# The last tile's sum over states: half of it during its scans, the rest by TensorE and VectorE

**Profiler page.** The page is one execution under the profiler, slowest core; times in us unless marked ns, Lnnn a source line. Parts: engine busy times, 40 slices in busy tenths (PEclk is TensorE's granted clock), DMA queues, the critical chain, the costliest instruction groups (busy, mean ns, idle before and its releaser), DMA issues. The chain is left out here.

```text
span 1626.3 us, 19835 instructions
## 1 busy us (share of the span) xinstructions
PE 1208.0 (74%) x5376; PEld 984.1 (61%) x5376; DVE 1393.7 (86%) x2262; ACT 915.5 (56%) x2326; POOL 784.5 (48%) x413
## 2 busy tenths in 40 slices
PE   2462959595959595969595959696967668888886
PEld 1351848484848474847474747484755556777775
DVE  3589999999989998899889989999989751999995
ACT  2856565656656665656565647574746212566563
POOL 0044545454545454545545454555555650455553
PEclk8775979797969796979697979797979779999997
DMA  2233131314141414040404141413231252444410
GB/s 79 52 82 66 59 91 48 92 47 99 40 100 39 111 26 112 27 111 26 112 27 111 30 108 31 107 36 102 39 95 40 71 178 68 147 156 150 139 62 26
DMA packets 80244, 127.69 MB, mean 79 GB/s; under 512 B 22160, under 2 KB 44304, under 8 KB 80144
## 3 DMA queue, kind: packets, MB, share of 16 engines
q1 hardware_dynamic: 80144, 126.67, 28.6%
HBM read 71.04 MB, written 29.62 MB: 62 GB/s over the span
## 5 line engine op out<-in xcount | busy, mean ns | idle before, releaser
L312 POOL TENSOR_TENSOR sb_decay<-sb_decay,sb_c_ring 128x1024 f32<-128x1024 f32 x256 | 599.1, 2356 | 584.5 <-DVE sb_inj L841 581.8
L854 DVE TENSOR_TENSOR_SCAN sb_decay<-sb_decay,dbx 128x1024 f32<-128x1024 f32 x256 | 571.5, 2273 | 13.7
L588 PE MATMUL p_y<-sb_decay,sb_ident 128*128 128x256 f32 x2048 | 495.9, 401 | 25.2 <-ACT sb_yo L421 13.6
L588 PEld LDWEIGHTS p_y<-sb_decay,sb_ident 128*128 128x128 f32 x2048 | 407.0, 202 | 93.8 <-ACT sb_yo L421 18.4
L439 ACT ACTIVATE sb_decay<-sb_dt,sb_a_neg 128x256 f32<-128x256 f32 x1024 | 426.7, 495 | 0.0
L524 PE MATMUL dbx<-sb_bd,sb_stack 48*128 48x256 f32 x1024 | 193.9, 324 | 245.8 <-DVE sb_decay L854 234.5
L524 PEld LDWEIGHTS dbx<-sb_bd,sb_stack 48*128 48x128 f32 x1024 | 150.0, 208 | 296.0 <-DVE sb_decay L854 263.3
L448 ACT ACTIVATE sb_sq<-sb_decay 128x64 f32<-128x64 f32 x256 | 78.8, 308 | 392.7 <-DVE sb_decay L854 391.1
L765 DVE TENSOR_SCALAR sb_decay<-sb_decay 128x1280 f32<-128x1280 f32 (+1 forms) x192 | 175.5, 914 | 27.5 <-ACT sb_decay L439 19.9
L537 PE MATMUL p_a<-sb_xconv,sb_w_dt 128*128 128x256 f32 x256 | 93.5, 528 | 72.8 <-DVE sb_xconv L710 72.8
L537 PEld LDWEIGHTS p_a<-sb_xconv,sb_w_dt 128*128 128x128 f32 x256 | 64.4, 264 | 91.1 <-DVE sb_xconv L710 39.0
(11 more groups left out here) (118 smaller groups left out, 1641.1 us busy)
## 6 DMA issues: line engine op xcount, KB each, us to landing
sb_c_ring<-c_d SPq DMA_DIRECT2D x128, 256.0 KB, 4.0
sb_stack<-sb_stage_hi SPq DMA_DIRECT2D x128, 66.0 KB, 2.5
sb_stack<-sb_stage_lo SPq DMA_DIRECT2D x128, 66.0 KB, 2.4
xc_d<-sb_xconv SPq DMA_DIRECT2D x16, 512.0 KB, 2.6
sb_stack<-sb_stage_hi SPq DMA_DIRECT2D x128, 64.0 KB, 2.3
y_d<-sb_yo SPq DMA_DIRECT2D x16, 512.0 KB, 3.0
sb_decay<-xc_d SPq DMA_DIRECT2D x16, 512.0 KB, 3.7
sb_decay<-y_d SPq DMA_DIRECT2D x16, 512.0 KB, 4.7
```

Source lines behind the costliest of these rows:

```text
L312: pl.tensor_tensor(h, h, cc, ALU.mult).then_inc(s_p, 1)
L588: ins = te.matmul(p_y[:, 0:B * T], ident[:, :], decay[1 - par][:, :, :, m * CH:(m + 1) * CH], start=(n == 0), stop=(n == N - 1))
L854: v.tensor_tensor_scan(hh, hh, dbx[:, b, :], 0.0, ALU.mult, ALU.add).then_inc(s_scan, 1)
```

**Old kernel.**

| what | value |
|---|---|
| median of three runs | 1631.15 us (1626.58, 1631.15, 1632.37) |
| the profiled execution's own time | 1628.12 us |
| its span in the profile | 1626.3 us |
| mean granted TensorE clock | 0.84 of full speed |
| VectorE busy | 1393.7 us, 86% |
| TensorE busy (matmul) | 1208.0 us, 74% |
| ScalarE busy | 915.5 us, 56% |
| GpSimd busy | 784.5 us, 48% |

**Task.**

```python
def step(h, inp):
    xt, dt, bt, ct, t = inp
    dA = jnp.exp(jnp.clip(dt[..., None] * A, -10.0, 0.0))
    dBx = dt[..., None] * bt[:, None, :] * xt[..., None]
    h = dA * h + dBx
    hn = jnp.clip(jnp.linalg.norm(h, axis=-1, keepdims=True), 1e-06, None)
    scale = jnp.where(hn > 10.0, 10.0 / hn, jnp.ones_like(hn))
    h = jnp.where(t % 16 == 15, h * scale, h)
    y = jnp.einsum('bn,ben->be', ct, h) + D_param * xt
    return (h, y)
...
y = selective_scan(x_conv, delta, A, Bm, Cm, D_param)
y = y * jax.nn.silu(z)
out = y @ out_proj_w.T + out_proj_b
```

**Patch.** For the last tile but one, the four sums of y are all taken in chunks 1 to 4 of the last tile. In chunks 5 and 6 TensorE sums the first four chunks of the last tile itself (products of 128 columns), and ScalarE copies them in chunk 7. Behind the last scan VectorE, not GpSimd, makes the products of the last chunk; TensorE then sums chunks 4 to 7 of channel groups 0 and 1, and VectorE those of groups 2 and 3 by reductions.

```diff
--- before.py
+++ after.py
@@ -146,7 +146,7 @@
         s_zero = sem("s_zero")
         s_dbx, s_scan, s_sq, s_n2, s_lg, s_scale = (sem(n) for n in ("s_dbx", "s_scan", "s_sq", "s_n2", "s_lg", "s_scale"))
         s_hs, s_clip, s_r, s_inj, s_p = (sem(n) for n in ("s_hs", "s_clip", "s_r", "s_inj", "s_p"))
-        s_y_ps, s_y, s_yo_st = sem("s_y_ps"), sem("s_y"), sem("s_yo_st")
+        s_y_ps, s_y, s_y_last, s_yo_st = sem("s_y_ps"), sem("s_y"), sem("s_y_last"), sem("s_yo_st")
 
         def pipeline(eng, body, last=None):
 
@@ -254,7 +254,11 @@
                     fill_stack(i + 1, 1)
                     fill_stack(i + 1, 2)
                 if inside(i, -1):
-                    sp.wait_ge(s_y, EG * i)
+                    if isinstance(i, int) and i == NT:
+                        sp.wait_ge(s_y, EG * (NT - 1) + 2)
+                        sp.wait_ge(s_y_last, 4)
+                    else:
+                        sp.wait_ge(s_y, EG * i)
                     sp.dma_start(y_d[bass.ds((i - 1) * P, P), :], yo[:, :, :].rearrange("p e n -> p (e n)")).then_inc(s_yo_st, 16)
                 if inside(i, 1):
                     load_c(i + 1, 0)
@@ -302,10 +306,7 @@
 
                 c, b = s // B, s % B
 
-                if isinstance(i, int) and i == NT - 1 and c == NCH - 1:
-                    pool.wait_ge(s_hs, NCH * i + c + 1)
-                else:
-                    pool.wait_ge(s_r, NCH * i + c + 1)
+                pool.wait_ge(s_r, NCH * i + c + 1)
                 pool.wait_ge(s_c[b][(c // 2) % 2], 16 * (2 * i + c // 4 + 1))
                 h = decay[par][:, b, c, :].rearrange("p (e n) -> p e n", e=EG)
                 cc = c_ring[:, b, c % 4, :].rearrange("p (o n) -> p o n", o=1).broadcast_to([P, EG, N * CH])
@@ -323,7 +324,7 @@
             def body(i, par):
                 for s in range(SLOTS):
                     if s < B:
-                        if inside(i, -1):
+                        if inside(i, -1) and not (isinstance(i, int) and i == NT):
                             weigh(i - 1, 1 - par, SLOTS - B + s)
                     elif inside(i, 0):
                         weigh(i, par, s - B)
@@ -458,7 +459,18 @@
                         decays(s - FIRST, 0)
                         decays(s - FIRST, 1)
 
+                def move_last(half, groups):
+
+                    act.wait_ge(s_y_ps, EG * (NT - 1) + half + 1)
+                    act.wait_ge(s_yo_st, 16 * (NT - 1))
+                    sc.activation(yo[:, 0:groups, :].rearrange("p e (b c t) -> p e b c t", b=B, c=NCH)[:, :, :, 4 * half:4 * half + 4, :].rearrange("p e b c t -> p e b (c t)"),
+                                  p_y[:, 0:groups * 128].rearrange("p (e b n) -> p e b n", e=groups, b=B), ACT.Copy).then_inc(s_y, 1)
+
                 old, now, soon = inside(i, -1), inside(i, 1), inside(i, 2)
+                final = isinstance(i, int) and i == NT - 1
+                if isinstance(i, int) and i == NT:
+                    move_last(1, 2)
+                    old = False
                 for c in range(NCH):
                     if inside(i, 0):
                         squares(B * c)
@@ -473,8 +485,12 @@
                             softplus(0)
                     if c == 1 and now:
                         softplus(1)
-                    if old and c in (1, 3, 5, 6):
+                    if final and 1 <= c <= EG:
+                        move_y(c - 1)
+                    elif old and not final and c in (1, 3, 5, 6):
                         move_y((1, 3, 5, 6).index(c))
+                    if final and c == 7:
+                        move_last(0, EG)
                     if c == 2 and soon:
                         move_xnt()
                     if c == 2 and now:
@@ -590,10 +606,38 @@
                     if hi == N:
                         ins.then_inc(s_y_ps, 1)
 
+                def gather_last(half, e):
+
+                    if half == 0 and e == 0:
+                        pe.wait_ge(s_p, SLOTS * (NT - 1) + SLOTS // 2)
+                        pe.wait_ge(s_y, EG * (NT - 1))
+                    if half == 1 and e == 0:
+                        pe.wait_ge(s_p, SLOTS * NT)
+                        pe.wait_ge(s_y, EG * (NT - 1) + 1)
+                    for n in range(N):
+                        m = e * N + n
+                        ins = te.matmul(p_y[:, e * 128:(e + 1) * 128], ident[:, :],
+                                        decay[(NT - 1) % 2][:, :, 4 * half:4 * half + 4, m * CH:(m + 1) * CH],
+                                        start=(n == 0), stop=(n == N - 1))
+                    if e == (1 if half else EG - 1):
+                        ins.then_inc(s_y_ps, 1)
+
                 old, now, soon = inside(i, -1), inside(i, 1), inside(i, 2)
+                if isinstance(i, int) and i == NT:
+                    gather_last(1, 0)
+                    gather_last(1, 1)
+                    old = False
+                final = isinstance(i, int) and i == NT - 1
+                if final:
+                    old = False
                 for c in range(NCH):
                     if inside(i, 0):
                         make_dbx(i, par, B * c + 1)
+                    if final and 1 <= c <= EG:
+                        gather_y(c - 1, 0, N)
+                    if final and c in (5, 6):
+                        gather_last(0, 2 * c - 10)
+                        gather_last(0, 2 * c - 9)
                     if c == 0 and now:
                         dt_proj(0)
                         dt_proj(1)
@@ -764,6 +808,23 @@
                     a = decay[par][:, :, :, PART[k] * CH:PART[k + 1] * CH].rearrange("p b c m -> p (b c) m")
                     v.tensor_scalar(a, a, EXP_M10, None, ALU.max).then_inc(s_clip, 1)
 
+                def finish_y(old):
+
+                    dve.wait_ge(s_hs, NCH * NT)
+                    c = NCH - 1
+                    for b in range(B):
+                        dve.wait_ge(s_c[b][(c // 2) % 2], 16 * (2 * (NT - 1) + c // 4 + 1))
+                        p = decay[old][:, b, c, :].rearrange("p (e n) -> p e n", e=EG)
+                        cc = c_ring[:, b, c % 4, :].rearrange("p (o n) -> p o n", o=1).broadcast_to([P, EG, N * CH])
+                        v.tensor_tensor(p, p, cc, ALU.mult).then_inc(s_p, 1)
+                    dve.wait_ge(s_p, SLOTS * NT)
+                    dve.wait_ge(s_yo_st, 16 * (NT - 1))
+                    for e in (2, 3):
+                        for b in range(B):
+                            v.tensor_reduce(yo[:, e, b * T + T // 2:(b + 1) * T].rearrange("p (c t) -> p c t", t=CH),
+                                            decay[old][:, b, 4:8, e * N * CH:(e + 1) * N * CH].rearrange("p c (n t) -> p c t n", t=CH),
+                                            AX_X, ALU.add).then_inc(s_y_last, 1)
+
                 now, soon, later = inside(i, 1), inside(i, 2), inside(i, 3)
 
                 def early(c):
@@ -831,6 +892,8 @@
                     last = isinstance(i, int) and i == NT and c == 0
                     if (inside(i, 0) and not first) or last:
                         h = bound(i, par, c)
+                    if last:
+                        finish_y(1 - par)
                     if inside(i, 0):
                         if c == 0:
                             dve.wait_ge(s_clip, PARTS * (i + 1))
```

**Forecast.** The prediction took the last tile's scans and the tail behind them as the bound: 23 us gained in the tail less 9 us of later scans, net 14, shaded to 12, giving 1619 us, range 1610 to 1630.

**Outcome.** The kernel now needs 1.3% less time.

The kernel with the change takes 1608.1 us (median of four runs, 1607.15 to 1611.12), against 1630.9 us before (four runs, 1626.58 to 1632.37). The ratio is 0.9865, with a 95% interval of 0.9845 to 0.9886.

A forecast was written before the change was run, and what follows sets the result against it.

The forecast's parts named there:

- slow start: In the sums behind the last scan: the first group takes 3.0 us more than each later one.
- What the second phase waits for: Behind the last bound: products, sums, copy and store hold the second phase, ending at 1347.3 us; its loads should not bind.
- a half group priced at 32 x 0.15 = 4.8 us: TensorE's sums of 128 columns: priced at the 0.15 us pace of short dbx matmuls, 4.8 us a group.
- columns alone would halve 7.17 to 3.6 us: TensorE's sums of 128 columns: 3.6 us a group by columns, set aside because loads of weights may not allow it.
- the sum: Last tile and tail together: 23 us gained behind the last bound less 9 us of later scans, net 14 us.
- The shading: On the net gain: 14 us lowered to 12, since the cost of a short matmul was unsure.
- The way to no gain: Half groups bound by weight loads at 7.17 us: scans end 19 us later, tail gains 18, time 1632 us.
- The whole groups in chunks 1 to 4: Last tile's scans: a whole group plus eight dbx matmuls, 7.17 + 1.20 = 8.4 us a chunk, for four chunks.
- VectorE's reductions: Behind the last scan: four reductions, about 4.9 us at the product's pace, hide beside TensorE's sums.

**Why the prediction missed.**

The main cause of the gain is the stretch between the last bound and the second phase, where nothing but the sum of y runs: 41.7 us before, 15.9 us after. Four whole groups of sums (33.2 us with the copies between them) became two half groups (9.7 us), with two more on VectorE beside them and the rest summed during the scans. Three parts of the change make up most of this, each shown by undoing it alone. Giving VectorE's two channel groups back to TensorE lengthens the stretch by 7.3 us; putting the last products back on GpSimd lengthens it by 2.3 us; taking the sums of chunks 0 to 3 out of the scans lengthens it by 7.0 us and shortens the scans by 2.35 us. These three do not add up to 25.8 us, because the two cuts of the sums multiply: half the chunks of half the groups is a quarter of the columns, and undoing one alone brings back a quarter more. Both cuts together are 33.2 - 9.7 = 23.5 us, and with the products' 2.3 us that is 25.8. The 23.5 us hold two small terms that no run undoes: three waits of 0.47 us for copies between whole groups, and 0.7 us less of slow start (3.0 before, 2.3 after).

- **What the second phase waits for.** The prediction took the path of the last bound, products, sums, copy and store as what the second phase waits for. That held. With the second phase's loads started 5.7 us later the kernel took 1607.3 us against 1608.1, so the loads did not bind, as the prediction assumed.
- **The step that failed: a half group priced at 32 x 0.15 = 4.8 us.** The rate was the length of eight short dbx products, 1.20 us, divided by eight. That length holds the last record's whole run (278 ns in the median), which does not grow with the count. Four such products took 0.74 us in the kernel before (the last row here), so four more cost 0.46 us, 0.115 each, and 32 x 0.115 is 3.7 us. These products are of type float32r and 256 columns wide and leave one record each, while the sums' float32 products leave two; that the same step fits the half groups is what the profile after measured.

```profile
1275.03 8.62 PE L588 MATMUL p_y<-sb_decay,sb_ident 128*128 128x256 f32 x32
...
1302.46 0.74 PE L524 MATMUL dbx<-sb_bd,sb_stack 48*128 48x256 f32 x4
```

In the profile after, two half groups take 7.41 us at the full clock, 3.7 us each, close to the other figure that the prediction named, "columns alone would halve 7.17 to 3.6 us". The term enters the sum twice. Behind the scans, sums forecast at 12.6 us took 9.7 (2.2 us of that from the two half groups, 0.7 from a slow start of 2.3 instead of 3.0 us), and the gain there was 25.8 instead of 23 us. In the scans, chunks 5 and 6 took 8.47 us each instead of 10.8, and the last tile paid 5.85 instead of 9 us. With 3.7 us in its place the same sum gives 25.2 - 5.0 = 20 us (six chunks: 4 x 8.4 + 2 x 8.6 = 50.8, less 45.8), and the measured stretches give 20.0. That they agree to the tenth is luck: the 0.7 us of slow start and 0.7 us of quicker chunks make up for 1.5 us that the sum leaves out, in the chunk of the first whole group.
- **The shading.** The prediction took 2 us off for its doubt about the short matmul and let the range end at 1610. That doubt had two sides: with a half group by its columns the sum gives 1631 - 20 = 1611 us, at the very edge of the range, so that no room was left on that side for the 2.8 us of the last point. The forecast of 12 us fell 10.8 short: 6 us by the half groups, 2 by this shading, 2.8 outside the sum.
- **The way to no gain**, half groups held by weight loads at the full 7.17 us, did not come about. The profile after has 64 weight loads in 7.22 us under the two half groups, so a load every 0.11 us, and 64 products in 7.41 us, at the same step. The Trainium skill (TensorE: Matmul & The Clock Gate, "LDWEIGHTS (loading the stationary operand)") puts a load at columns / 1.2 ns, by which 128 columns are an estimated 107 ns. The trace is in line with it: a load cost no more than the 0.11 us that a product took. Which of the two sets that step no run here shows.
- **The whole groups in chunks 1 to 4**, priced at 8.4 us a chunk, measured 8.24 us, save the first: its sums ran partly at the lower clock (0.74 granted) and took 9.70 us, VectorE waited 2.72 us for the dbx behind it, and the chunk took 9.9 us. In the kernel before, the first group took 8.62 us (the first row above). With the products on GpSimd and with the loads later it took 8.62 and 8.54 us, and there the last tile paid 4.8 and 4.7 us instead of 5.85; so about 1.1 us of the price is the clock and not the change.
- **VectorE's reductions**, priced at 4.9 us, took 7.20 us. They still ended 2.5 us ahead of TensorE's sums, so that miss cost nothing.
- **Outside the sum.** The medians lie 22.8 us apart, 2.8 us more than the two stretches give. The second phase was 1.7 us shorter in the profile after. Its first 16 matmul records took 3.69 us at a granted clock of 1.00, instead of 5.37 us with 3.4 of them at 0.51; but with the loads later they took 5.38 us again, and the phase was still 0.9 us shorter than before. Why is not shown. The time ahead of the last tile's first sums, 1.8 us longer in the profile after, offsets it. The other 3.0 us lie between the profiled executions and the medians and are not attributed; the runs of before spread over 6 us.

**What to carry to other kernels.**

Sums that run alone in the gap between two phases are worth moving even where they fill an engine that the scans wait for: here two half groups in a chunk cost the scans 1.2 us each time, 2.35 in all, and spared 6.3 us of sums behind them. Price a shorter matmul from products of the same type and weights, halved by its columns, and let the range hold both bounds. Take the rate of a short batch from two batches of different counts, not from its length divided by its count. Split what is left of such a gap over idle engines by their measured rates, and look which one the next step waits for.

**What the runs showed of the hardware.**

At the full clock, TensorE's records of float32 products came every 112 ns with 128 columns (33 take 3.95 us and 64 take 7.41 in the kernel after) and every 216 ns with 256 columns (16 take 3.72 us and 32 take 7.17 in the kernel before). The profile's length of one weight load is not its price. For line 619 of the kernel after, the counts, then the shortest, median and longest in ns, and the first and last start are

```profile
L619 PEld LDWEIGHTS p_y<-sb_decay,sb_ident x192: 186/192/334, 1312.3 to 1347.9; 128*128 128x128 f32 x192
L619 PE MATMUL p_y<-sb_decay,sb_ident x192: 274/275/579, 1312.3 to 1348.0; 128*128 128x128 f32 x192
```

Records of 192 ns that follow each other every 112 ns overlap, and so do products of 275 ns, so neither length can be multiplied by a count.

VectorE's reductions are slower than its products of the same size. The same view, first of the kernel after, then of the kernel that sums nothing of the last tile during its scans:

```profile
L824 DVE TENSOR_REDUCE sb_yo<-sb_decay x4: 1850/1861/1866, 1338.6 to 1343.9; 128x64 f32<-128x1024 f32 x4
```

```profile
L816 DVE TENSOR_REDUCE sb_yo<-sb_decay x4: 3571/3585/3596, 1338.9 to 1349.4; 128x128 f32<-128x2048 f32 x4
```

A reduction of 1024 elements takes 1.86 us and one of 2048 takes 3.59 us, against 1.22 us for a product of 1024 (two take 2.36 us). The Trainium skill (VectorE: DVE Perf Modes, "The perf-mode tier table (the rule you actually need)") puts both operations at the same 1x in float32. Here they differ, and the measurement decides. These reductions read every 16th element; whether that is the reason no run here shows.

In the kernel after, TensorE began the sums behind the last scan at 1.2 GHz, after 9.3 us without work, as its stretches show (columns: stretch, its length, busy time and records of each engine, granted clock, DMA share, GB/s):

```profile
1332.00:1335.00 3.00, 0.00 (x0) 0.00 (x0) 2.63 (x3) 0.62 (x2) 0.81 (x1) 0.70 1.06 366
1335.00:1338.50 3.50, 0.00 (x0) 0.00 (x0) 2.86 (x4) 0.99 (x3) 0.00 (x0) 0.50 0.96 306
1338.50:1342.00 3.50, 3.41 (x16) 3.41 (x17) 3.47 (x3) 0.00 (x0) 0.00 (x0) 0.50 0.04 14
```

The granted clock is 0.50 while the first 16 records take 3.41 us. At 2.4 GHz, during the scans, two half groups took 7.41 us, here 9.69: the lower clock costs 2.3 us of the 15.9.
